# Graph attention: the reciprocal root of two norms by ScalarE's square root and VectorE's reciprocal, with longer lags between stages

**Profile.** How to read it: one execution, slowest core, us unless ns; L and a number is a source line. 1 busy time by engine, 2 the same in 40 slices (tenths; PEclk the granted TensorE clock), 3 DMA queues, 4 the chain that set the end, 5 groups by cost and what they waited for, 6 DMA issues and landing times. The chain is left out here.

```text
span 3867.5 us, 89198 instructions
## 1 busy us (share of the span) xinstructions
PE 3141.1 (81%) x19833; PEld 2378.0 (61%) x19833; DVE 3208.9 (83%) x10124; ACT 2567.1 (66%) x5605; POOL 2448.0 (63%) x2399
## 2 busy tenths in 40 slices
PE   0011112999999995999999998999999999999993
PEld 0011111666666664888888886777777777777772
DVE  3877774777777777888888883799999999999997
ACT  0025665566665553888888885477887878878777
POOL 2014444777777773787878785566666666667662
PEclk9999999999999996999999998999999999999996
DMA  2037776777777774888888885567777777777773
GB/s 59 4 109 258 261 260 217 216 231 232 233 233 221 216 219 162 300 300 297 298 298 298 297 298 202 181 210 228 233 229 233 234 227 234 227 232 233 228 231 115
DMA packets 492578, 869.36 MB, mean 225 GB/s; under 512 B 71082, under 2 KB 99256, under 8 KB 492364
## 3 DMA queue, kind: packets, MB, share of 16 engines
q1 hardware_dynamic: 452124, 813.78, 64.5%
q0 software_dynamic: 38752, 53.67, 5.7%
q10 hardware_dynamic: 1600, 0.80, 0.1%
HBM read 584.09 MB, written 309.39 MB: 231 GB/s over the span
## 5 line engine op out<-in xcount | busy, mean ns | idle before, releaser
L1870 POOL DMA_INDIRECT att_rows<-h,att_slot_src x588 | 700.9, 1192 | 217.4 <-issue 145.8
L1110 POOL DMA_INDIRECT conv_rows<-messages,conv_slot_src x588 | 616.7, 1049 | 201.6 <-issue 174.3
L1879 POOL TENSOR_TENSOR att_scaled<-att_n1n,k_g_row 128x512 f32<-128x512 f32 x196 | 250.7, 1279 | 290.8 <-ACT att_n1n L1998 277.2
L795 POOL TENSOR_SCALAR msg_y_out<-msg_x_in,msg_inverse,msg_offset 128x128 f32<-128x128 f32 x196 | 162.6, 842 | 374.9 <-DVE msg_offset L757 374.9
L1197 ACT ACTIVATE conv_own_x<-conv_y_in,k_roots 128x128 f32<-128x128 f32 x784 | 250.3, 390 | 184.6 <-DMA conv_y_in<-messages 183.8
L1998 ACT ACTIVATE att_n1n<-att_n,att_small,att_guess 128x128 f32<-128x128 f32 x784 | 339.6, 484 | 2.5 <-DVE att_small L2173 2.5
L2011 ACT ACTIVATE att_out_sb<-att_n,att_small,att_guess 128x128 f32<-128x128 f32 x784 | 338.7, 486 | 1.2 <-DVE att_small L2173 1.1
L811 PE MATMUL msg_edges<-msg_ones,msg_hot 96*128 96x1 bf16 x588 | 46.9, 172 | 325.5 <-DVE msg_hot L738 325.5
L1473 POOL TENSOR_SCALAR emb_x_out<-emb_mixed,emb_small 128x128 f32<-128x128 f32 x392 | 222.3, 575 | 136.1 <-DVE emb_small L1437 136.1
L1482 POOL TENSOR_TENSOR emb_x_biased<-emb_x_out,k_bt_row 128x512 f32<-128x512 f32 x196 | 249.1, 1271 | 72.7 <-DVE emb_x_out L1446 71.3
L1032 DVE TENSOR_TENSOR conv_hot<-c_lane,k_slot_rel 128x384 f32<-128x384 f32 x196 | 109.4, 558 | 205.3 <-PE conv_sum_ps L212 205.3
(11 more groups left out here) (219 smaller groups left out, 10062.9 us busy)
## 6 DMA issues: line engine op xcount, KB each, us to landing
msg_x_in<-in_x SPq DMA_DIRECT2D x49, 1024.0 KB
messages<-msg_y_out SPq DMA_DIRECT2D x49, 1024.0 KB, 5.1
conv_y_in<-messages SPq DMA_DIRECT2D x196, 256.0 KB
conv_scale_in<-scale_rows SPq DMA_DIRECT2D x196, 256.0 KB, 3.7
outT<-conv_o_out SPq DMA_DIRECT2D x196, 256.0 KB, 3.9
emb_x_in<-in_x SPq DMA_DIRECT2D x196, 256.0 KB
emb_o_in<-outT SPq DMA_DIRECT2D x196, 256.0 KB, 2.9
x<-emb_x_biased SPq DMA_DIRECT2D x196, 256.0 KB
```

Of the source, the lines that this page charges most:

```text
L1110: pool.indirect_dma_start(out=rows[:, s.slot, t, :], out_offset=None, in_=y, in_offset=bass.IndirectOffsetOnAxis(ap=slot_src[:, s.slot, t: ...
L1870: pool.indirect_dma_start(out=rows[:, s.slot, c, :], out_offset=None, in_=h, in_offset=bass.IndirectOffsetOnAxis(ap=slot_src[:, at:at + 1] ...
L1879: pool.tensor_tensor(scaled[:, b], n1n[:, b], k["g2_row"][:].unsqueeze(1).to_broadcast([P, TILES, D]), ALU.mult).then_inc(scaled_ready, 1)
```

**Timings so far.**

- median of 3 runs: 3853.07 us (3850.91 to 3853.49)
- the profiled execution: 3869.26 us, its span 3867.5 us
- TensorE (PE) busy: 3141.1 us, 81%
- VectorE (DVE) busy: 3208.9 us, 83%
- ScalarE (ACT) busy: 2567.1 us, 66%
- GpSimd (POOL) busy: 2448.0 us, 63%

**Reference program.**

```python
h = jax.nn.relu(_ln(x @ W1 + b1, g1, bt1))
h_src = h[row]
ef = jnp.concatenate([h_src, h[col]], axis=1)
edge_weights = jax.nn.sigmoid(jax.nn.relu(ef @ We1 + be1) @ We2 + be2)[:, 0]
aggr = jax.ops.segment_sum(edge_weights[:, None] * h_src, col, num_segments=n)
gate = jax.nn.sigmoid(jnp.concatenate([h, aggr], axis=-1) @ Wg + bg)
h_new = gate * aggr + (1.0 - gate) * h
return _ln(h_new, g2, bt2)
...
x = _layernorm(x + _L1_gnn_ref(x, ...), axis=-1)
```

**Change tried.** In the attention, the integer guess and the twelve Newton operations on VectorE go. ScalarE takes the square root of the 128x32 variances as the last operation of its list in the step, and VectorE takes the reciprocal one step later; the shift follows. All else that is computed stays. The lags of almost all stages change as well: `pairs` and `rectify` now run one step after the copy that they need, `sum_rows` one step after `weigh_hot`, and everything behind them comes two steps later; the store moves from lag 26 to 28.

```diff
--- before.py
+++ after.py
@@ -1782,7 +1782,6 @@
         stats = m.sb("stats", [P, 2, 2 * COLS, 6])
         small = m.sb("small", [P, 2, 5, 2 * COLS])
         guess = m.sb("guess", [P, 2, 2, 2 * COLS])
-        bits = m.sb("bits", [P, 2, 2 * COLS], I32)
         Wg_sum, Wg_less = m.sb("Wg_sum", [P, D]), m.sb("Wg_less", [P, D])
         be2_less = m.sb("be2_less", [P, 1])
         loop_rest = m.sb("loop_rest", [P, units * TILES])
...
-        NEWTON = 12
...
@@ -1853,7 +1851,7 @@
                     sp.dma_start(OUT[s.u], out_sb[:, s.slot % BATCH]).then_inc(stored[s.slot % BATCH], 16)
 
                 with sp.If(k["is_regular"]):
-                    over_units(sp, units, [(1, load_rel), (2, load), (4, load_hT), (4, load_keep), (AHEAD + 13, load_x1), (AHEAD + 23, store)], RING)
+                    over_units(sp, units, [(1, load_rel), (2, load), (5, load_hT), (6, load_keep), (AHEAD + 15, load_x1), (AHEAD + 25, store)], RING)
                     for q in stored:
                         sp.wait_ge(q, units // BATCH * 16)
 
@@ -1881,7 +1879,7 @@
 
                 with pool.If(k["is_regular"]):
                     pool.wait_ge(rows_clear, 1)
-                    over_units(pool, units, [(1, gather), (AHEAD + 15, scale)], RING)
+                    over_units(pool, units, [(1, gather), (AHEAD + 17, scale)], RING)
 
             @block.tensor
             def _(pe):
@@ -1948,7 +1946,7 @@
                     last.then_inc(loops_turned, 1)
                     pe.wait_ge(rest_ready, 1)
                     over_units(pe, units, delayed(AHEAD, [
-                        (3, dot), (5, gates), (1, turn_edges), (7, turn_n1), (3, sum_rows), (1, pairs)]), RING)
+                        (4, dot), (7, gates), (1, turn_edges), (9, turn_n1), (5, sum_rows), (2, pairs)]), RING)
 
             @block.scalar
             def _(act):
@@ -1986,6 +1984,13 @@
                     if late(s, 2):
                         act.wait_ge(gated_ready, s.u - 1)
                     act.activation(gT[:, b], g_ps[:], ACT.Sigmoid, bias=k["bg"][:]).then_inc(g_ready, 1)
+
+                def root(j):
+                    c = j.slot // BATCH
+                    act.wait_ge(widened, batch(j) + 1)
+                    if late(j, 2 * BATCH):
+                        act.wait_ge(inverted, batch(j) - 1)
+                    act.activation(guess[:, c, 0], small[:, c, 1], ACT.Sqrt).then_inc(rooted, 1)
 
                 def apply1(s, half):
                     b, c = s.slot % 2, s.slot // BATCH
@@ -2023,8 +2028,8 @@
                     act.wait_ge(rest_ready, 1)
                     act.dma_start(keep_rows.rearrange("(b q) s -> q b s", q=per), rest_rows[:]).then_inc(keep_stored, 16)
                     over_units(act, units, delayed(AHEAD, [
-                        (3, weigh), (5, squash), (1, copy_edges), (14, lambda s: apply1(s, 0)), (7, copy_n1), (14, lambda s: apply1(s, 1)),
-                        (22, lambda s: apply2(s, 0)), (1, rectify), (22, lambda s: apply2(s, 1))]), RING)
+                        (4, weigh), (7, squash), (1, copy_edges), (16, lambda s: apply1(s, 0)), (9, copy_n1), (16, lambda s: apply1(s, 1)),
+                        (24, lambda s: apply2(s, 0)), (2, rectify), (24, lambda s: apply2(s, 1)), (11, ends_batch(root), NEXT)]), RING)
                     act.wait_ge(keep_stored, 16)
 
             @block.vector
@@ -2136,40 +2141,14 @@
                     dve.wait_ge(scaled_v, batch(j) + 1)
                     dve.scalar_tensor_tensor(small[:, c, 1], small[:, c, 2], 0.25, small[:, c, 1], ALU.mult, ALU.add).then_inc(widened, 1)
 
-                def halve(j):
-
+                def invert(j):
                     c = j.slot // BATCH
-                    dve.wait_ge(widened, batch(j) + 1)
-                    dve.tensor_scalar(bits[:, c], small[:, c, 1].bitcast(I32), 1, None, ALU.arith_shift_right).then_inc(halved, 1)
-
-                def estimate(j):
-                    c = j.slot // BATCH
-                    dve.wait_ge(halved, batch(j) + 1)
-                    dve.tensor_scalar(guess[:, c, 1].bitcast(I32), bits[:, c], -1.0, float(0x5f3759df), ALU.mult, ALU.add).then_inc(guessed, 1)
-
-                def refine(step):
-
-
-                    def run(j):
-                        c = j.slot // BATCH
-                        value, product, root = small[:, c, 1], guess[:, c, 0], guess[:, c, 1]
-                        if step == 0:
-                            dve.wait_ge(guessed, batch(j) + 1)
-                        else:
-                            dve.wait_ge(newton, batch(j) * NEWTON + step)
-                        if step % 4 == 0:
-                            dve.tensor_tensor(product, value, root, ALU.mult).then_inc(newton, 1)
-                        elif step % 4 == 1:
-                            dve.tensor_tensor(product, product, root, ALU.mult).then_inc(newton, 1)
-                        elif step % 4 == 2:
-                            dve.tensor_scalar(product, product, -0.5, 1.5, ALU.mult, ALU.add).then_inc(newton, 1)
-                        else:
-                            dve.tensor_tensor(root, root, product, ALU.mult).then_inc(newton, 1)
-                    return ends_batch(run)
+                    dve.wait_ge(rooted, batch(j) + 1)
+                    dve.reciprocal(guess[:, c, 1], guess[:, c, 0]).then_inc(inverted, 1)
 
                 def shift(j):
                     c = j.slot // BATCH
-                    dve.wait_ge(newton, (batch(j) + 1) * NEWTON)
+                    dve.wait_ge(inverted, batch(j) + 1)
                     dve.scalar_tensor_tensor(small[:, c, 4], small[:, c, 0], -0.5, guess[:, c, 1], ALU.mult, ALU.mult).then_inc(shifted, 1)
 
                 with dve.If(k["is_regular"]):
@@ -2180,12 +2159,9 @@
                     dve.memset(stats[:], 0.0).then_inc(cleared, 1)
                     dve.wait_ge(cleared, 1)
                     over_units(dve, units, [(0, copy_slots)] + delayed(AHEAD, [
-                        (9, ends_batch(total), NEXT), (10, refine(3), NEXT), (4, differ), (9, ends_batch(square), NEXT), (10, refine(4), NEXT),
-                        (0, picks), (9, ends_batch(widen), NEXT), (10, refine(5), NEXT), (3, keep), (9, ends_batch(halve), NEXT),
-                        (10, refine(6), NEXT), (3, weigh_hot), (9, ends_batch(estimate), NEXT), (10, refine(7), NEXT), (6, multiply),
-                        (9, refine(0), NEXT), (10, refine(8), NEXT), (6, mix), (9, refine(1), NEXT), (10, refine(9), NEXT),
-                        (16, residual), (9, refine(2), NEXT), (10, refine(10), NEXT), (16, measure2), (10, refine(11), NEXT),
-                        (8, measure1), (10, ends_batch(shift), NEXT)]), RING)
+                        (11, ends_batch(total), NEXT), (6, differ), (11, ends_batch(square), NEXT), (0, picks),
+                        (11, ends_batch(widen), NEXT), (5, keep), (4, weigh_hot), (12, ends_batch(invert), NEXT), (8, multiply),
+                        (12, ends_batch(shift), NEXT), (8, mix), (18, residual), (18, measure2), (10, measure1)]), RING)
 
 
 VECTORS = {"gcn_b": "L0_gnn_gcn_b", "rs_b": "L0_gnn_rs_b",
```

More of the change, by code:

```diff
@@ L1798, in attend @@
          changeT_ready, g_product, g_ready, gated_ready, mixed, n1_turned, n1_copied, measured1, measured2, totalled, gapped,
-         squared, scaled_v, widened, halved, guessed, newton, shifted, n1_ready, scaled_ready, n2_ready, out_ready) = (
+         squared, scaled_v, widened, rooted, inverted, shifted, n1_ready, scaled_ready, n2_ready, out_ready) = (
             m.sem(n) for n in ("rows_clear", "cleared", "folded", "loops_ready", "loops_turned", "rest_ready", "keep_stored",
@@ L1803, in attend @@
                                "changeT_ready", "g_product", "g_ready", "gated_ready", "mixed", "n1_turned", "n1_copied",
-                               "measured1", "measured2", "totalled", "gapped", "squared", "scaled_v", "widened", "halved",
-                               "guessed", "newton", "shifted", "n1_ready", "scaled_ready", "n2_ready", "out_ready"))
+                               "measured1", "measured2", "totalled", "gapped", "squared", "scaled_v", "widened", "rooted",
+                               "inverted", "shifted", "n1_ready", "scaled_ready", "n2_ready", "out_ready"))
         tiled = lambda ap: ap.rearrange("p (t f) -> p t f", t=TILES)
-        NEWTON = 12
         def batch(s):
```

**Predicted.** The prediction took TensorE's own stream as the limit, VectorE just below; 5 us (steady part) + 6 (drain) - 3 (lags) = 8 us gained, hence 3845 us, with a range of 3818 to 3865.

**After the run.** The edit cost 3.5% of the run time.

The changed kernel takes 3987.03 us (median of 4 runs, 3986.06 to 3990.49) beside 3851.99 us for the kernel before: a ratio of 1.0354, with a 95% interval from 1.0336 to 1.0372. It is 135 us slower. The profiled execution has a span of 3984.4 us.

What follows compares the result with a forecast made beforehand.

Steps and rivals of the forecast that it cites:

- TensorE as the limit: Attention stage: TensorE's own stream, 7.04 us per unit, sets the pace, with VectorE just below it.
- The failed step: Lags of the attention stages: two more steps between first load and last store cost perhaps 3 us; stretched lags give slack.
- The gain forecast: Whole kernel: 5 + 6 - 3 = 8 us less than before, hence 3845 us.
- 5 us in the steady part: Attention stage, roughly 1400 us: 5 us come back, no more than 7, from TensorE's idle time of 1.5 us in 300.
- 6 us from shorter chains in the drain: Drain, where TensorE has stopped and VectorE is busy: shorter chains for the last batches give about 6 us.
- 3 us lost to the lags: Attention: two more steps of lag between first load and last store cost perhaps 3 us.
- The work taken from VectorE: VectorE, per batch of four units: Newton rounds of 2.9 us and two integer steps go, a 343 ns reciprocal comes; net 2.5 us.
- The table loads: ScalarE, alternating sigmoid and square root: a possible reload each way is absorbed by 5.6 us idle per batch and a step's slack.
- the strongest way to a slower kernel: ScalarE's reloads delay PSUM copies; TensorE waits 0.5 us in 49 batches, plus full-length lag steps: about 3880 us.

**Why the prediction was wrong, and where its steps held.**

**The main cause.** The kernel became 135 us slower (3987.03 beside 3851.99 us) because the longer lags moved GpSimd's multiply onto operations of VectorE that it blocks, at a cost that VectorE had no time for. Gathered rows lie in a ring of eight units, and the operation that frees a place (`sum_rows` on TensorE) now runs two steps later, so the gathers wait for TensorE (158.8 us in 500). The multiply of 1.29 us stands behind them in GpSimd's list, and starts when VectorE is at its pick (`picks`, 128x384) or its slot copy (`copy_slots`, 12 integers per partition). Those went from 570 to 1058 ns and from 473 to 1787 ns. In the 30.2 us that a batch of four units takes in the trace (3278.64 to 3308.87 us), the pick twice (1.73 and 1.12 us), the copy (1.94) and the 128x32 square (1.42) last 4.8 us longer than the same operations undisturbed (0.55, 0.55, 0.15, 0.18, as in the kernel with the multiply moved). Without that VectorE would need 25.4 us, less than the 28.1 us of TensorE. Two runs show it. With GpSimd's multiply put ahead of its gathers, and all else as changed, the kernel took 3844.7 us. With one tile of four multiplied, and the gathers still waiting (142.4 us in 500), it took 3846.3 us; there the multiply is shorter and also lies beside other operations of VectorE, and the run doesn't part the two. The longer lags without the square root, Newton steps kept, gave 4064.5 us, with the same waits of the gathers (183.1 us in 500); but in that build VectorE also stood still for about 3 us in each lap of its loop of eight units, where the instruction queue moved packets (165 over the run, 67 in the changed kernel), so its 212 us are not the price of the lags alone.

**TensorE as the limit.** The prediction took TensorE's own stream, 7.04 us per unit, as the limit, with VectorE just below. For the kernel before that held, and with the multiply moved TensorE does every unit in 7.03 or 7.04 us and is busy for 500 of 500 us. But it was taken over to the changed kernel with VectorE's durations as they had been. There the collisions took more from VectorE than the Newton steps gave back, and TensorE waited for it (23.0 us in 500, in 24 waits).

**The failed step** is the one on the lags: they were priced as two more steps between the first load and the last store, 3 us, and as slack that could only help. What a lag does to a ring was not worked out: GpSimd waited for ScalarE before each multiply (88.5 us in 500), and this kept the multiply over VectorE's statistics, which it does not slow, in most units. Once in four units it did hold VectorE, a 128x32 operation of 1273 ns in place of 207, and TensorE hardly felt it. With the new lags the wait for ScalarE went. The price was 142 us, the difference to the kernel with the multiply moved, and not 3.

**The gain forecast**, 8 us less than before, is what the kernel with the multiply moved shows: a ratio of 0.9978 (0.9968 to 0.9989), 8 us. But only one of its three terms came out, and that the sum fits is luck. Its terms were 5 us in the steady part (at most 7, TensorE's idle time), 6 us from shorter chains in the drain, and 3 us lost to the lags. In the traces the last 175 units of the attention, counted by TensorE's turn of edges, took 1242.8 us before and 1231.1 with the multiply moved: 11.7 us less, more than the bound of 7. The start, before these units, took 6 us less too, which no term had. From the last unit's turn of edges to the end it was 84.0 us before. With the longer lags alone it was 96.3, 12 us more and not 3. Without the Newton steps, and with a plain copy in place of the root, it was 88.4: the shorter chains gave 8 us, near the 6 forecast. With the root and its table loads it was 93.3 (as changed) and 94.8 (multiply moved), so the loads took 5 to 6 us back, which no term had. Each of these is one execution. The work taken from VectorE was sized well, 2.5 us per batch: its busy time fell from 493.89 to 445.10 us in 500, 2.7 us per batch. But 1.1 us of that is the 128x32 operation that the multiply no longer holds (1273 to 203 ns), and the 364 ns counted for the last product of a Newton round held such waits too.

**The table loads.** The prediction said that a reload each way would be absorbed by ScalarE's idle time and a step of slack, and named the opposite as the strongest way to a slower kernel, at 3880 us. The trace has two loads of 1283 ns per batch. With the longer lags and the multiply moved TensorE waits for nothing in the steady stretch, loads and all: there the step held. In the changed kernel, where VectorE has no time left, replacing the square root by a copy (no loads) gave 3951.0 us, 36 us less. With square root and loads but the lags of before, the kernel took 4102.2 us: the loads made TensorE wait 1.6 us in half of the batches, so the absorption hangs on the lags and not on ScalarE's share of idle time. In the other half it waited 3.3 to 4.8 us, because VectorE stood still for 4 to 6 us in each lap of its loop, most likely while its code was loaded again, and how much of the 250 us is the table loads' is open.

**The clock**, which no term of the sum had. Summing the steps of the changed kernel beyond 7.035 us, from one unit's turn of edges on TensorE to the next, gives 143 us: 58 us in 80 steps that are up to 2 us too long, and 85 us in 18 steps that are 3 to 7 us too long (before: 11 us, none of them over 0.6). The long ones hold a fall of the granted clock to the 1.2 GHz level, behind waits of TensorE of 1.2 to 1.7 us; two records of a 128x384 matmul took 1.65 in place of 0.91 us. It fell behind 18 of 42 waits of over 1 us, and behind nine of the ten that were longer than 1.5. A mean clock near 0.96 over 500 us means some 40 us at 1.2 GHz there, or 20 us lost: about 60 of the 143 us, an estimate. The Trainium skill, "TensorE: Matmul & The Clock Gate", section "HAM oscillation — how this bites in real kernels", tells of a throttle that comes back in the waits between bursts of matmuls; the trace agrees in that the clock falls behind waits, though no wait of TensorE in the steady part of this kernel was longer than 1.74 us.

**Who blocks whom.** In this trace the multiply (two inputs, both in SBUF) stretches VectorE's pick (two SBUF inputs), its integer copy and its small 128x32 product, and leaves alone the statistics (one input) and the subtraction with one input in PSUM: 0.67 us with the multiply over it and without. The Trainium skill, "SBUF — State Buffer", section "Who interferes with whom", says that GpSimd and VectorE share a port pair, which whoever issues first has for its whole instruction, and that VectorE contends for it with two SBUF inputs or in a two-port mode. This trace agrees on which operations are held: the slot copy ends 0.04 us after the multiply. It does not agree on who comes first: the copy of 0.15 us started at 3307.02, 0.62 us ahead of the multiply's recorded start, beside the last gather, and was held all the same. Gathers alone do not hold it (154 ns with a gather over it, in the kernel with the multiply moved). Why the hold begins so early is open. That rule on the ports, laid beside the timeline before the prediction, would have shown that the multiply's place decides what it costs VectorE.

**What to carry to other kernels.**

Before a lag is changed, go through each ring: who frees a place, at which step, and who waits for it; an engine that is off the critical path has its phase set by such waits. Where GpSimd and VectorE share an operand port, that phase is a cost: look in the timeline at what VectorE does while GpSimd computes, and place GpSimd's arithmetic behind its own operand rather than behind its gathers. Before a variant is read as the test of one thing, compare its instruction queue and the idle time behind each engine's loop branch with those of the other kernels: in two of the builds here VectorE stood still in each lap, as it did not in the changed kernel. On a kernel whose TensorE is full, count a recurrent wait of over a microsecond at more than its length, since the clock may fall behind it.

**What was not expected of the hardware.**

- Behind a wait of TensorE of 1.2 to 1.7 us the granted clock fell to the 1.2 GHz level in 18 cases of 42, for up to 10 us; behind waits of 3.3 to 4.8 us, with square root and old lags, in 19 of 19.
- In two of the builds (the longer lags alone; square root and reciprocal with the lags of before) VectorE stood still for 2 to 6 us at each turn of its loop of eight units, with 165 and 162 packets in the instruction queue in place of 67 to 69. In the other five it did not.
- With a GpSimd multiply of 1.29 us behind a gather, a VectorE copy of 12 integers per partition took 1.94 us in place of 0.15, more than the multiply itself lasts.
- The square root of 128x32 took 230 ns on ScalarE, and the two table loads around it 2566 ns.
